# A decoder layer over 16 sequences: SyncE's residual move and zero rows earlier in the loop, two GpSimd waits on VectorE

## The chip, the cores and the metric

The kernel runs on one core of one Trainium2 chip. The metric is the device time of one execution in microseconds; shorter is better. A core has five engines with a queue each: TensorE (PE in the profile; PEld is its weight load), VectorE (DVE), ScalarE (ACT), GpSimd (POOL) and SyncE (SP), which here issues every transfer. Engines run side by side and meet only at semaphores; each takes its own queue strictly in order, and a wait holds up all that stands behind it.

## The reference

Input x has 16 sequences of 256 tokens by 256 channels, the context 16 of 256 by 128, all float32. Three sublayers follow each other, each on the layer norm of x (no scale or shift) and each added to x:

```
x = x + self_attention(norm(x))      # softmax over the query axis, scores / 16
x = x + cross_attention(norm(x), c)  # 16 heads of 16, scores / 4, biases, output projection
x = x + mix(norm(x))                 # token shift, sigmoid gate, squared ReLU
```

In the third one, with p the previous token's row (zero for the first): xr = p + mu_r (x - p), xk = p + mu_k (x - p), r = sigmoid(xr W_r), k = xk W_k, and the output is r times (relu(k) squared) W_v.

## The kernel before

A batch is one sequence: 256 tokens are two tiles of 128 partitions, or 256 channels are two tiles in the transposed form. Sixteen batches run through a software pipeline. For each engine an order is written out by hand as a list of pieces: `FILL` for the start, `ORDER` for the loop body (batches 8 to 15, two passes in each of four turns of a hardware loop, so eight passes), and `DRAIN` for the end. `o_write0@4` in the loop is the first half of the piece o_write for the batch four behind the pass's own. At any time up to six batches are at work in different stages.

To keep precision, a float32 operand of a product is split in a high part (rounded to the matmul's format, by ScalarE) and a low part (full minus high, by VectorE or GpSimd), and a product is three matmuls.

One batch goes through these pieces:

- Self attention: normalisation 1 (`stats1`, `moments1` on VectorE, `rstd1` on GpSimd, `apply1` on VectorE), transposes and products on TensorE, `v_lo` on GpSimd (line 638, tile V) for the low part of the values, the attended product `out` on TensorE (V, PT), and `attended` on VectorE (line 1153), which adds x. When it is done, SyncE may load a later x (`load_x`, line 439). GpSimd's `res_bias` adds the output bias to the sum (x1b), and SyncE's `res_late` (line 511) moves it to x1b_late, since it is needed much later.
- Cross attention: normalisation 2, queries and keys. SyncE stacks their high and low parts in QX and KX (`k_stack`, `q_stack`, line 485, three transfers each). A spare row of each head in QX first holds zeros (`q_zero`, line 494); TensorE's 16 maximum products (`max0` to `max15`, line 988) with that row give scores whose row maxima VectorE takes (`max_take`, line 1167); `turn` transposes the maxima, and SyncE writes them into the spare row (`rows`, line 516). Then the 16 score products (`head0` to `head15`, line 1000) come out with the maximum subtracted, ScalarE takes the exponentials, and TensorE weighs the values (`weigh0` to `weigh3`, line 1015), which also gives the denominators. The results go to DRAM and back in another layout: `o_write0` and `o_write1` (line 525), `den_read` (line 533), `val_read` (544), reciprocals on VectorE (`rec`), `rec_write` (551), `rec_read` (558), and GpSimd divides. `proj` on TensorE is the output projection (w_wo, catT), `projected` on VectorE adds x1b_late (line 1182).
- Mixing: normalisation 3 with `apply3` (line 1115, h<-x,mv,rs; `apply2` has the same line and names), the transpose h3T, GpSimd's `step` (x - p, line 673), VectorE's `mix0` (mixr) and `mix1` (mixk, which shares its memory with act and bears that name in the rows; line 1193), GpSimd's `mix_lo0` and `mix_lo1` (line 678, XR and XK), the gate, key and value products on TensorE, GpSimd's square of the keys (`act_sq`, line 685), `gated`, `last_sum` and SyncE's `store`.

QX, KX and the moved residual have two buffers each, for even and odd batches. Semaphores are monotone counters. Two are touched by the change: LN[3]["s_h"] counts the done `apply3`, and mix_ready[1] the done `mix1`. `q_zero` and `q_stack` of a batch wait until all 16 score products of the batch two before it have been made (score_filled), since those read the same QX; `res_late` waits for the sum x1b and for `projected` of the batch two before.

Of the kernel before, what the change touches and what calls it, by code (L numbers as in the profile page):

```python
# [149 lines left out]

ORDER = {
    "sync": """
        load_c@1 o_write0@4 load_x@0 den_read0@4 val_read0@4 o_write1@4 k_stack1@2 rec_write0@4 den_read1@4
        k_stack0@2 rec_write1@4 rec_read0@4 val_read1@4 rows@3 q_zero@2 rec_read1@4 res_late@3 q_stack0@2
        q_stack1@2 store@5""",
    "gpsimd": """
        step@5 mix_lo0@5 mix_lo1@5 rstd2@2 act_sq@5 act_lo@5 divide0@4 last_sum@5 divide1@4 cat_lo0@4 cat_lo1@4
# [83 lines left out]
def decoder(nc, x, ctx_in, w_query, w_key, w_value, wq, bq, wk, bk, wv, bv, wo, bo, w_r, w_k, w_v, mu_r, mu_k, out):  # L241
    es = ExitStack()
    with es:
# [6 lines left out]
        def sem(name):  # L250
            return es.enter_context(nc.semaphore(name))

        def sems(name, n=2):
            return [sem(f"{name}{i}") for i in range(n)]
# [13 lines left out]
        LN = {}  # L268
# [81 lines left out]
        step_ready, mix_ready, mix_hi, mix_lo = sem("step_ready"), sems("mix_ready"), sems("mix_hi"), sems("mix_lo")  # L350
# [7 lines left out]
        def first(b):  # L358
            return isinstance(b, int) and b == 0
# [249 lines left out]
        def _(pool):  # L609
# [13 lines left out]
            def pad(n):  # L623
                pool.memset(QX[n][:, :, :].bitcast(F32), 0.0)
                pool.memset(KX[n][:, :, :].bitcast(F32), 0.0).then_inc(ready_pad, 1)

            def rstd(n, b):

                ln = LN[n]
                pool.wait_ge(ln["s_mv"], b + 1)  # L630
                pool.tensor_tensor(ln["ve"][:, :], ln["mv"][:, :, 1], eps[:, :], ALU.add).then_inc(ln["s_ve"], 1)  # L631
                pool.wait_ge(ln["s_ve"], b + 1)
                pool.tensor_tensor(ln["rs"][:, :], ln["ve"][:, :], half[:, :], ALU.pow).then_inc(ln["s_rs"], 1)  # L633

            def low_of(full, parts, b, high, done):

                pool.wait_ge(high, b + 1)
                pool.tensor_tensor(parts[:, 1, :, :], full[:, :, :], parts[:, 0, :, :].bitcast(F32), ALU.subtract).then_inc(done, 1)  # L638

            def values(b, n):  # L640

                pool.wait_ge(emptied("vx", b), uses("vx", b))
                if some(NG * (b - 1)):
                    pool.wait_ge(pv_done, NG * (b - 1))
                pool.tensor_tensor(VX[n][:, :, :, 0:DK], vx_full[:, :, :].rearrange("p t (h d) -> p t h d", d=DK),
                                   bv_r[:, :].rearrange("p (h d) -> p h d", d=DK).unsqueeze(1).to_broadcast([P, NT, H, DK]),
                                   ALU.add).then_inc(values_ready, 1)

            def residual_bias(b, n, pair):
                pool.wait_ge(emptied("out", b), uses("out", b))  # L650
                if some(16 * pair):
                    pool.wait_ge(late_moved[n], 16 * pair)
                pool.tensor_tensor(x1b[n][:, :, :], x1[:, :, :], bo_r[:, :].unsqueeze(1).to_broadcast([P, NT, D]),
                                   ALU.add).then_inc(x1b_ready, 1)
# [11 lines left out]
            def divide_low(b, t):  # L666
                pool.wait_ge(cat_hi[t], b + 1)
                pool.tensor_tensor(catT[:, 1, t, :], OD[:, t, :], catT[:, 0, t, :].bitcast(F32), ALU.subtract).then_inc(cat_lo[t], 1)  # L668

            def token_step(b):  # L670

                pool.wait_ge(tail_taken, tail_uses("h3T", b))
                pool.tensor_tensor(step[:, :, :], h3T[:, :, 1:T + 1], h3T[:, :, 0:T], ALU.subtract).then_inc(step_ready, 1)  # L673

            def mix_low(b, n):
                pool.wait_ge(mix_hi[n], b + 1)
                full, parts = ((mixr, XR), (mixk, XK))[n]
                pool.tensor_tensor(parts[:, 1, :, :], full[:, :, :], parts[:, 0, :, :].bitcast(F32),  # L678
                                   ALU.subtract).then_inc(mix_lo[n], 1)
# [17 lines left out]
            def piece(name, k, b, n, pair):  # L697
                if name == "pad":
                    pad(k)
                elif name == "rstd":  # L700
                    rstd(k, b)
                elif name == "v_lo":
                    low_of(v_full, V, b, v_hi, v_split)
                elif name == "values":
                    if first(b):
                        pool.wait_ge(loaded["small"], 16 * 6)
                    values(b, n)
                elif name == "res_bias":
                    residual_bias(b, n, pair)
                elif name == "divide":  # L710
                    divide(b, k)
                elif name == "cat_lo":
                    divide_low(b, k)
                elif name == "step":
                    token_step(b)
                elif name == "mix_lo":
                    mix_low(b, k)
                elif name == "act_sq":
                    key_square(b)
                elif name == "act_lo":  # L720
                    key_low(b)
                elif name == "last_sum":
                    last_sum(b)
# [554 lines left out]
```

## Time and profile before

| what | value |
|---|---|
| median of 3 runs (range) | 624.35 us (620.94 to 627.41) |
| the profiled execution's own time | 622.13 us |
| its span, first to last instruction | 620.3 us |
| busy: TensorE, VectorE, ScalarE, GpSimd | 539.3, 434.6, 337.7, 276.0 us |
| share of the span | 87%, 70%, 54%, 44% |
| chain that ended last | TensorE 38%, DMA 18%, VectorE 17%, SyncE's queue 12% |
| bytes moved | 60.88 MB, mean 98 GB/s |

The busy shares are means over the whole span. In the timelines a row is one instruction, or several alike that follow each other (their number stands behind x); the bracket at a row's end, where there is one, says how long the engine had been idle and what released it. A matmul's end is modelled. For SyncE a row is the issue of a transfer, not the transfer itself.

### The profile page before, as it was taken

The page shows a single profiled execution, that of the slowest core. Times are in us where ns is not written, and L with a number is a line of the kernel's source. Part 1 is how long each engine was busy: PE and PEld are TensorE (multiplying, and loading weights), DVE is VectorE, ACT ScalarE, POOL GpSimd, SP SyncE. Part 2 cuts the span into 40 slices and gives each one's busy share as a digit, 9 for nine tenths or more (in the row PEclk, how much of TensorE's full clock was granted, in tenths as well). Part 3 has the DMA queues.
Part 4 walks back from the last instruction along what each step waited for, and adds up shares of the span by engine and source line. Part 5 has one row for each costly group of instructions (what it writes and reads, how often), then busy time and mean ns, then how long its engine had stood idle before and what let it go on. Part 6 is the DMA issues. An engine that isn't in the chain of part 4 may idle for free.

```text
span 620.3 us, 13545 instructions
## 1 busy us (share of the span) xinstructions
PE 539.3 (87%) x4327; PEld 445.5 (72%) x4327; DVE 434.6 (70%) x923; ACT 337.7 (54%) x684; POOL 276.0 (44%) x320
## 2 busy tenths in 40 slices
PE   7498997989899798989888979889898989798996
PEld 6385766777778577776867768677777686676785
DVE  4178594968877596969697896969696979563320
ACT  3251555657484556666574838465665657454511
POOL 5036113345454446354553535364635553525353
PEclk9699999999999899999999999999999999989999
DMA  5546536462737456462636455565637453612300
GB/s 121 102 90 111 75 87 113 98 118 73 144 61 166 65 113 122 97 132 82 124 71 138 77 115 118 95 120 104 128 85 124 114 97 88 114 36 64 97 26 18
DMA packets 74473, 60.88 MB, mean 98 GB/s; under 512 B 16032, under 2 KB 72384, under 8 KB 74432
## 3 DMA queue, kind: packets, MB, share of 16 engines
q1 hardware_dynamic: 74432, 60.36, 48.3%
q8 instruction: 23, 0.38, 0.3%
q14 instruction: 18, 0.15, 0.1%
HBM read 17.57 MB, written 12.85 MB: 49 GB/s over the span
## 4 chain that ended last, share of the span: by engine, by line
PE 38%; DMA 18%; DVE 17%; SPq 12%; issue 8%; POOL 3%; ACT 3%; DVEq 0%; POOLq 0%; ACTq 0%
PE work L883 9%; PE tailb L883 8%; PE score L1000 6%; DVE mx L1167 6%; DMA hden<-o_dram 5%; PE outb L1015 5%; PE max L988 5%; SPq L485 4%; DMA QX<-QS 3%; DMA QX<-mxT 3%; DVE act L1193 3%; DMA OR<-r_dram 2%; DMA cin<-in_ctx 2%; DMA o_dram<-OU 2%; PE work L891 2%
## 5 line engine op out<-in xcount | busy, mean ns | idle before, releaser
L1167 DVE TENSOR_REDUCE mx<-max 128x2 f32<-128x512 f32 x256 | 166.8, 681 | 13.7 <-PE max L988 11.4
L782 ACT ACTIVATE E<-score 128x512 f32<-128x512 f32 x256 | 144.9, 597 | 44.9 <-PE score L1000 41.4
L988 PE MATMUL max<-KX,QX 128*128 128x512 f32 x256 | 104.5, 442 | 17.9 <-DVE mx L1167 8.8
L1000 PE MATMUL score<-QX,KX 128*128 128x256 f32 x512 | 97.7, 295 | 19.4 <-DMA QX<-mxT 11.2
L1000 PEld LDWEIGHTS score<-QX,KX 128*128 128x128 f32 x512 | 78.0, 191 | 34.1 <-ACT E L782 14.8
L988 PEld LDWEIGHTS max<-KX,QX 128*128 128x128 f32 x256 | 45.6, 189 | 47.7 <-DVE mx L1167 31.8
L1015 PE MATMUL outb<-E,VX 128*32 128x256 f32 x1024 | 67.7, 391 | 0.0
L664 POOL TENSOR_TENSOR OD<-OD,OR 128x256 f32<-128x256 f32 x32 | 23.4, 732 | 73.4 <-DMA OR<-r_dram 48.2
L1015 PEld LDWEIGHTS outb<-E,VX 128*32 128x32 f32 x1024 | 28.0, 111 | 23.5 <-issue 5.9
L685 POOL TENSOR_TENSOR step<-act 128x512 f32<-128x512 f32 x16 | 16.6, 1040 | 63.2 <-ACT act L814 63.2
L1115 DVE SCALAR_TENSOR_TENSOR h<-x,mv,rs 128x256 f32<-128x256 f32 x64 | 39.3, 654 | 5.0 <-POOL rs L633 4.9
L1137 DVE TENSOR_REDUCE nmax<-work 128x2 f32<-128x512 f32 x15 | 10.4, 691 | 42.1 <-PE work L883 42.1
L638 POOL TENSOR_TENSOR V<-v_full,V 128x512 fp32r<-128x512 f32 x16 | 20.5, 1284 | 35.3 <-ACT V L768 35.3
L673 POOL TENSOR_TENSOR step<-h3T 128x512 f32<-128x512 f32 x16 | 16.6, 1041 | 43.7 <-ACT h3T L800 43.7
L678 POOL TENSOR_TENSOR XR<-mixr,XR 128x512 fp32r<-128x512 f32 x16 | 21.4, 1340 | 30.8 <-ACT XR L805 30.8
L633 POOL TENSOR_TENSOR rs<-ve,half 128x2 f32<-128x2 f32 x48 | 33.3, 695 | 3.8
L1182 DVE TENSOR_TENSOR x<-tailb,x1b_late 128x512 f32<-128x512 f32 x16 | 11.1, 692 | 33.6 <-PE tailb L883 33.6
L631 POOL TENSOR_TENSOR ve<-mv,eps 128x2 f32<-128x2 f32 x48 | 9.3, 195 | 51.2 <-DVE mv L1108 51.1
L883 PE MATMUL tailb<-w_wo,catT 128*128 128x256 f32 x192 | 28.0, 299 | 1.9 <-POOL catT L668 1.9
L678 POOL TENSOR_TENSOR XK<-act,XK 128x512 fp32r<-128x512 f32 x16 | 20.5, 1281 | 19.7 <-ACT XK L805 19.7
L883 PE MATMUL tailb<-w_wvf,KA 128*128 128x256 f32 x192 | 26.6, 288 | 2.4 <-POOL KA L690 2.4
L789 ACT ACTIVATE OU<-outb 128x512 f32<-128x512 f32 x32 | 19.2, 599 | 16.5 <-PE outb L1015 16.5
(159 smaller groups left out, 1184.4 us busy)
## 6 DMA issues: line engine op xcount, KB each, us to landing
KX<-KS SPq DMA_DIRECT2D x96, 128.0 KB, 4.1
QX<-QS SPq DMA_DIRECT2D x96, 128.0 KB, 4.6
o_dram<-OU SPq DMA_DIRECT2D x32, 256.0 KB, 2.1
xin<-in_x SPq DMA_DIRECT2D x16, 256.0 KB, 2.8
x1b_late<-x1b SPq DMA_DIRECT2D x16, 256.0 KB, 3.3
OD<-o_dram SPq DMA_DIRECT2D x32, 128.0 KB
OR<-r_dram SPq DMA_DIRECT2D x32, 128.0 KB
out<-ff SPq DMA_DIRECT2D x16, 256.0 KB, 4.1
```

The lines of the kernel that those rows point to most:

```text
L485: sp.dma_start(dst[row:row + DK, heads, :].bitcast(F32), parts[:, par, part, :].bitcast(F32)).then_inc(done, 16)
L633: pool.tensor_tensor(ln["rs"][:, :], ln["ve"][:, :], half[:, :], ALU.pow).then_inc(ln["s_rs"], 1)
L638: pool.tensor_tensor(parts[:, 1, :, :], full[:, :, :], parts[:, 0, :, :].bitcast(F32), ALU.subtract).then_inc(done, 1)
L664: pool.tensor_tensor(OD[:, t, :], OD[:, t, :], OR[:, t, :], ALU.mult).then_inc(cat_ready[t], 1)
L678: pool.tensor_tensor(parts[:, 1, :, :], full[:, :, :], parts[:, 0, :, :].bitcast(F32), ALU.subtract).then_inc(mix_lo[n], 1)
L782: act_e.activation(E[:, h % PB, :], scoreb[h % 2][:, :], ACT.Exp, scale=HEAD_SCALE).then_inc(exp_done, 1)
L883: ins = pe.matmul(dst, lhs[:, a, k, cols_l], rhs[:, b, k, cols_r], start=(k == 0 and i == 0), stop=(k == tiles - 1 and i == 2))
L988: ins = pe.matmul(max_bank(name)[:, :], QX[n][:, i, tile(t)], KX[n][:, i:H:HB, :], start=True, stop=True)
L1000: ins = pe.matmul(scoreb[h % 2][:, T * t:T * (t + 1)], KX[n][:, h, tile(t)], QX[n][:, h % HB, :], start=True, stop=True)
L1015: ins = pe.matmul(outb[VW * j:VW * (j + 1), T * (g % 2):T * (g % 2 + 1)], VX[n][:, t, h, :], E[:, h % PB, T * t:T * (t + 1)], start=(t == ...
L1115: ins = dve.scalar_tensor_tensor(out=ln["h"][:, t, :], in0=src[:, t, :], scalar=ln["mv"][:, t, 0:1], in1=ln["rs"][:, t:t + 1].to_broadcast ...
L1167: dve.tensor_reduce(mx[:, t, i:H:HB], max_bank(name)[:, :].rearrange("p (h k) -> p h k", h=2), AX.X, ALU.max).then_inc(max_taken, 1)
```

## The change

In the loop's order for SyncE `res_late` and `q_zero` now stand right behind `o_write0`; before, `q_zero` stood behind `rows` and `res_late` behind `rec_read1`. The other pieces keep their order. GpSimd's order is the same; in the loop, `v_lo` now first waits for `apply3` of the batch three before its own, and `mix_lo0` also for `mix1` of its own batch. The start and the end of the program are unchanged.

```diff
     "sync": """
-        load_c@1 o_write0@4 load_x@0 den_read0@4 val_read0@4 o_write1@4 k_stack1@2 rec_write0@4 den_read1@4
-        k_stack0@2 rec_write1@4 rec_read0@4 val_read1@4 rows@3 q_zero@2 rec_read1@4 res_late@3 q_stack0@2
+        load_c@1 o_write0@4 res_late@3 q_zero@2 load_x@0 den_read0@4 val_read0@4 o_write1@4 k_stack1@2
+        rec_write0@4 den_read1@4 k_stack0@2 rec_write1@4 rec_read0@4 val_read1@4 rows@3 rec_read1@4 q_stack0@2
         q_stack1@2 store@5""",
...
+            def in_loop(b):
+                return not isinstance(b, int)
+
...
                 elif name == "v_lo":
+                    if in_loop(b):
+                        pool.wait_ge(LN[3]["s_h"], b - 2)
                     low_of(v_full, V, b, v_hi, v_split)
...
                 elif name == "mix_lo":
+                    if in_loop(b) and k == 0:
+                        pool.wait_ge(mix_ready[1], b + 1)
                     mix_low(b, k)
```

SyncE in the loop, behind the first output write (o_dram<-OU): x1b_late<-x1b is the residual's move, QX<-KX the zero rows, xin the load of x. L429 marks instructions that set a register.

```order
 L525 DMA o_dram<-OU 128x2x256
 L429 ISA
+L511 DMA x1b_late<-x1b 128x512
+L429 ISA
+L494 DMA QX<-KX 2x8x256
+L429 ISA
 L439 ISA
 L439 DMA xin<-in_x 128x2x256
```

Both now stand ahead of the load of x and all that follows it.

SyncE in the same pass, behind the rows of maxima (QX<-mxT); OR<-r_dram is the second read of reciprocals, QX<-QS the query stack.

```order
 L516 DMA QX<-mxT 2x8x256
-L494 DMA QX<-KX 2x8x256
-L429 ISA
-L558 DMA OR<-r_dram 128x1x256
-L429 ISA
-L511 DMA x1b_late<-x1b 128x512
+L429 ISA
+L558 DMA OR<-r_dram 128x1x256
 L429 ISA
 L485 DMA QX<-QS 16x8x256 x3
```

Between the rows of maxima and the query stack only the read of reciprocals is left.

GpSimd in the loop, with the semaphores that an instruction waits for, before:

```order
L637 REGISTER_ALU
L638 TENSOR_TENSOR V<-v_full,V 128x512 [waits v_hi]
L672 ISA
L673 TENSOR_TENSOR step<-h3T 128x512 [waits tail_taken]
L678 TENSOR_TENSOR XR<-mixr,XR 128x512 [waits mix_hi0]
L678 TENSOR_TENSOR XK<-act,XK 128x512 [waits mix_hi1]
L631 TENSOR_TENSOR ve<-mv,eps 128x2 [waits ln2_moments]
```

and with the change (lines below 672 of the file move down by 3):

```order
L637 REGISTER_ALU [waits ln3_h]
L638 TENSOR_TENSOR V<-v_full,V 128x512 [waits v_hi]
L672 ISA
L673 TENSOR_TENSOR step<-h3T 128x512 [waits tail_taken]
L681 TENSOR_TENSOR XR<-mixr,XR 128x512 [waits mix_hi0,mix_ready1]
L681 TENSOR_TENSOR XK<-act,XK 128x512 [waits mix_hi1]
L631 TENSOR_TENSOR ve<-mv,eps 128x2 [waits ln2_moments]
```

The order is the same; ln3_h (the done apply3) is waited for ahead of the low part of the values, mix_ready1 (the done mix1) at the low part of the gate's mix.

## Rows read from the trace of the kernel before

**Rows 1.** The page, part 1: busy us, share of the span, instructions.

```profile
span 620.3 us, 13545 instructions
...
PE 539.3 (87%) x4327; PEld 445.5 (72%) x4327; DVE 434.6 (70%) x923; ACT 337.7 (54%) x684; POOL 276.0 (44%) x320
```

**Rows 2.** Timeline, TensorE: start us, length us, work, count, idle before and releaser.

```profile
236.52 0.39 PE L1000 MATMUL score<-QX,KX 128*128 128x256 f32 x1 [0.98 <-DMA QX<-mxT]
...
338.01 0.74 PE L1000 MATMUL score<-QX,KX 128*128 128x256 f32 x4 [0.96 <-DMA QX<-mxT]
...
345.17 1.07 PE L1015 MATMUL outb<-E,VX 128*32 128x256 f32 x16
347.22 0.50 PE L988 MATMUL max<-KX,QX 128*128 128x512 f32 x1 [0.98 <-DMA QX<-QS]
...
352.97 1.68 PE L883 MATMUL work<-V,PT 128*128 128x256 f32 x12
354.49 0.64 PE L1000 MATMUL score<-QX,KX 128*128 128x256 f32 x4
...
358.81 1.59 PE L883 MATMUL tailb<-w_wr,XR 128*128 128x256 f32 x12
...
372.53 0.74 PE L1000 MATMUL score<-QX,KX 128*128 128x256 f32 x4 [1.62 <-DMA QX<-mxT]
...
474.18 0.38 PE L1000 MATMUL score<-QX,KX 128*128 128x256 f32 x1 [1.63 <-DMA QX<-mxT]
```

**Rows 3.** Waits, whole span: who waited for what, total us, times, longest.

```profile
PE max L988 <- DMA QX<-QS: 4.9, 6, 1.0
```

**Rows 4.** Timeline, VectorE, one period.

```profile
344.10 0.69 DVE L1182 TENSOR_TENSOR x<-tailb,x1b_late 128x512 f32<-128x512 f32 x1 [0.58 <-PE tailb L883]
...
347.04 1.88 DVE L1115 SCALAR_TENSOR_TENSOR h<-x,mv,rs 128x256 f32<-128x256 f32 x2 [0.25 <-POOL rs L633]
...
353.64 1.92 DVE L1193 SCALAR_TENSOR_TENSOR act<-step,muk_c,h3T 128x256 f32<-128x256 f32 x2
355.48 0.86 DVE L1153 SCALAR_TENSOR_TENSOR x<-work,rden,xin 128x256 f32<-128x256 f32 x2
...
363.17 0.87 DVE L1115 SCALAR_TENSOR_TENSOR h<-xin,mv,rs 128x256 f32<-128x256 f32 x2
```

**Rows 5.** Timeline, GpSimd, the same period.

```profile
346.97 1.28 POOL L638 TENSOR_TENSOR V<-v_full,V 128x512 fp32r<-128x512 f32 x1
...
353.86 1.41 POOL L678 TENSOR_TENSOR XR<-mixr,XR 128x512 fp32r<-128x512 f32 x1 [1.66 <-ACT XR L805]
...
364.06 1.04 POOL L685 TENSOR_TENSOR step<-act 128x512 f32<-128x512 f32 x1 [4.46 <-ACT act L814]
```

**Rows 6.** By line, VectorE: count, ns min/median/max, first and last start.

```profile
L1153 DVE SCALAR_TENSOR_TENSOR x<-work,rden,xin x30: 466/472/484, 51.2 to 524.7; 128x256 f32<-128x256 f32 x30
...
L1193 DVE SCALAR_TENSOR_TENSOR act<-step,muk_c,h3T x32: 468/477/1525, 116.5 to 604.8; 128x256 f32<-128x256 f32 x32
```

**Rows 7.** Timeline, SyncE's queue: start us, length of the issue us.

```profile
336.24 0.54 SPq L494 DMA_DIRECT2D QX<-KX  x1
336.96 0.63 SPq L558 DMA_DIRECT2D OR<-r_dram  x1
337.86 0.54 SPq L511 DMA_DIRECT2D x1b_late<-x1b  x1
338.64 3.91 SPq L485 DMA_DIRECT2D QX<-QS  x6
...
350.55 0.36 SPq L525 DMA_DIRECT2D o_dram<-OU  x1
356.51 0.38 SPq L439 DMA_DIRECT2D xin<-in_x  x1
...
369.22 0.57 SPq L516 DMA_DIRECT2D QX<-mxT  x1
```

**Rows 8.** Stretch of time: length, busy us by engine, granted clock, DMA share, GB/s.

```profile
350.50:356.50 6.00, 6.00 (x59) 4.96 (x61) 5.71 (x11) 5.28 (x11) 2.45 (x2) 1.00 0.12 44
```

## The prediction

> **What bounds the kernel now.** I read the page's busy line first: in a span of 620.3 us TensorE is busy 87%, VectorE 70%, ScalarE 54% and GpSimd 44% [rows 1]. No engine is full, so the time lies in hand-overs, and the next view is the timeline of TensorE over one run of the loop body. A run begins at the first score matmul (338.01) and the next begins at 372.53; from the first such row of the loop's steady part (236.52) to the last (474.18) there are seven periods, 237.66 us, a mean of 33.95 us [rows 2]. In the shown period two of TensorE's stops matter here: 0.98 us before the first maximum product (347.22), which waits for the query stack's transfers, and 1.62 us before the next score (372.53), which waits for the row of maxima to be moved [rows 2]. The table of waits shows the first kind six times, 4.9 us together [rows 3].
>
> VectorE's timeline of the same stretch shows what makes it late. Two of its steps are long: the third normalisation's apply takes 1.88 us and the key mix 1.92 us [rows 4]. By operation, an unhindered instruction of the mix takes 0.477 us (median), the longest 1.525 us [rows 6]. GpSimd's timeline tells why: its low part of the values runs from 346.97 to 348.25, over the apply that began at 347.04, and its low part of the gate's mix from 353.86 to 355.27, over the key mix that began at 353.64 [rows 4, 5]. Both VectorE steps read two tensors from SBUF.
>
> SyncE's timeline closes the circle. It sits idle from the first output write (350.55, 0.36 long) until the load of x (356.51), which waits for VectorE's attended sum; then it issues without much air to the row of maxima at 369.22, on which the next period's first score waits [rows 2, 7]. So the period is: first score, output projection, apply, maxima and mixes, attended sum, load of x, SyncE's queue, rows of maxima, first score.
>
> **The change, part by part.**
>
> *SyncE.* Behind the rows of maxima two entries disappear ahead of the query stack. Zero rows take from 336.24 to 336.96, 0.72 us, and the residual's move from 337.86 to the stack's first issue at 338.64, 0.78 us [rows 7]. The six stack transfers thus go out 1.50 us earlier. The last of them released the first maximum product at 347.22; 1.50 earlier is 345.72, and TensorE is done with the work before it at 345.17 + 1.07 = 346.24 [rows 2]. The idle 0.98 us goes, and TensorE is 0.98 us earlier from there on. The residual's 256 KB move into a stretch in which the DMA engines are busy for a share of 0.12 [rows 8] and SyncE is idle, so the move costs nothing there: it needs a residual sum and an earlier projection, and the later of the two, VectorE's, ends at 344.10 + 0.69 = 344.79 [rows 4]. If that cover were gone it would cost its 0.78 us of issue.
>
> The zero rows bring a wait with them: all sixteen scores of the batch whose output is just being written. They stand in the queue ahead of the load of x, the reads of denominators and values, the second output write and the key stack. The last scores end at 354.49 + 0.64 = 355.13 [rows 2], so in the timing of before SyncE would stop until then, issue by about 355.9 and still be ahead of 356.51.
>
> *GpSimd, low part of the values.* It now starts when the apply ends. The apply shrinks from 1.88 us to two unhindered instructions; I take 0.88 us for the pair (the attended sum, two instructions of 0.472 us, lasts 0.86 [rows 4, 6]): 1.00 us off VectorE. The low part ends near 347.92 + 0.1 + 1.28 = 349.3; its reader, the attended product, starts at 352.97 [rows 2], or 351.99 when moved up: covered.
>
> *GpSimd, low mix.* It waits for the key mix, whose pair shrinks from 1.92 to 0.88: 1.04 us off VectorE. Begun about 353.7 it ends near 355.0, its reader, the gate product, starts at 358.81 [rows 2]: covered. Queued behind it are the other low mix and the second normalisation's reciprocal root; the former waits for ScalarE anyway. Bounds for these waits: nothing, or the few tenths by which the root could be late for VectorE, which I keep for the range.
>
> The low mix now runs beside the attended sum. That step reads one input from PSUM and one from SBUF and has never been slow: 466 to 484 ns over all 30 instructions [rows 6]. I price it at nothing.
>
> The rows put a collision at 1.00 and 1.04 us (one instruction of 1.525 instead of 0.477 [rows 6]), and my sum goes by that. The Trainium skill, page "SBUF — State Buffer", section "Who interferes with whom", says that a VectorE instruction with two SBUF inputs and a GpSimd one that reads SBUF shut each other out for the whole instruction, whichever issues first; by that a collision could cost up to GpSimd's 1.28 us, and two of them 2.5 us a period instead of 2.04.
>
> *The sum for one period.* VectorE alone would bring the attended sum from 355.48 to 353.44. But it also waits for the attended product, which ends at 352.97 + 1.68 = 354.65 and moves up by the 0.98 to 353.67. So it starts about 353.7 and ends about 354.6, 1.8 us earlier. SyncE is held by the zero rows until 355.13 - 0.98 = 354.15, issues them (0.72) and comes to the load of x at about 354.95, against 356.51: 1.55 us gained. From there to the rows of maxima are 12.71 us [rows 7] in which the change touches nothing, with VectorE's stretch beside it gaining 1.8. So a period gains 1.55 us here; where the idle time before the first maximum is shorter it gains less, and I take 1.45. Seven periods are 10.2 us, the last pass adds about 0.5 for its shorter apply. The start and the end of the program keep their order and their collisions. From the profiled execution's 622.13 us (1.8 more than its span) the forecast is 622.13 - 10.7 = 611.4, said as 611.5. The median of the runs, 624.35, lies 2.2 above that execution, its spread is 620.94 to 627.41.
>
> **Rivals.** *Half of it (0.22).* A wait takes the place of the ones removed: the denominators' read follows the second output write and the key stack, and SyncE's 12.71 us contain its landing. If that landing, or ScalarE's copy for the second output write, doesn't move with SyncE, a period gains only TensorE's mean idle, 4.9 / 6 = 0.8 us [rows 3]: 5.6 us, 616.5. For it: that stretch is a string of transfers. Against: everything in it is issued after the load of x, by the same queue.
>
> *The collision moves (0.05).* GpSimd's square of the keys starts at 364.06 just as the first normalisation's apply, which began at 363.17, is over [rows 4, 5]. Should the square get in first, the apply pays what the other one paid, about 1.0 us a period: 611.5 + 7 = 618.5. Against: the square must gain 0.9 us on VectorE, and both hang on the same reductions. The SBUF page's rule named above, that issue order decides who is shut out, is this rival.
>
> *No gain (0.08).* The moved operations were hidden and the first score's wait of 1.62 us takes up the rest; or the waits land elsewhere in GpSimd's order: about 622.
>
> *Slower (0.05).* The zero rows' wait stops SyncE. Every us by which the last scores come later than the attended sum goes straight to the load of x, the denominators and the rows of maxima. It decides once it exceeds what VectorE gives: the load of x would have to come 2.4 us after 354.95 to be 0.9 us later than now, seven times: 628.5. Against it: the last scores are queued directly behind the attended product on TensorE (354.49 after 352.97).
>
> That the change doesn't do what it says I exclude: the emitted order of both engines shows the waits and the moved entries in the loop, and only there.
>
> **Chances and range.** The likeliest case, both gains, has 0.60 and by itself 608 to 615. 1% of 624.35 is 6.2 us, about what a measurement of this kernel tells from no change; faster means under 618.1. That takes the likeliest case, some 0.13 of the half case and 0.02 of the moved collision: 0.75. Within 1%: 0.20. Slower: 0.05. Low end: VectorE's whole 2.04 us in each of the loop's eight passes, 16.3, gives 605.8, said as 605. High end: the half case plus the 2.2 us by which a median may lie over one execution, and the moved collision: 620.
>
> **What would show it.** In the loop no instruction of the third apply or the key mix over 0.5 us; GpSimd's low values and low mix beginning as those end; no idle time before the first maximum product for the query stack; the load of x about 16.9 us after the first score (18.5 now) and a period of about 32.5 us. A new wait of SyncE for TensorE's scores behind the first output write must end before the attended sum does, or nearly. I would be wrong if the attended sum came earlier while the rows of maxima did not (the half case), if the first normalisation's apply grew to 1.5 us (the moved collision), or if the load of x came later than 18.5 us after the first score (the slower case).

## The result and the profile after

The changed kernel took 619.47 us (median of 20 runs, 614.56 to 624.14) against 624.41 for the kernel before (20 runs beside it, 617.02 to 627.76): a ratio of 0.9926, 95% interval 0.9901 to 0.9951 (ratios leave out runs over 1.5% above the fastest of their kernel, so they are not exactly those of the medians). It is faster, by 4.9 us where 12.85 were forecast (611.5 from 624.35). Two later comparisons of the same two kernels gave 0.9858 and 0.9854 (below), so the gain is 0.5 to 1.9% by their intervals. All of them stay short of the forecast's 2.1%.

The profiled execution took 617.66 us. The page, part 1 (busy us, share of the span, instructions):

```profile
span 615.9 us, 13557 instructions
...
PE 541.4 (88%) x4327; PEld 447.0 (73%) x4327; DVE 420.7 (68%) x923; ACT 337.4 (55%) x684; POOL 275.6 (45%) x320
```

Against [rows 1] only VectorE's busy time moved much, 434.6 to 420.7. That is 13.9 us, and thirteen shortened steps of about 1 us in the seven periods (seven applies; six key mixes, as the one of the first period had not been long) are most of it. The steps that had been long, by line (count, ns min/median/max, first and last start; the first two rows are of the seven periods alone, the third of the whole span):

```profile
L1122 DVE SCALAR_TENSOR_TENSOR h<-x,mv,rs x28: 473/477/485, 250.0 to 458.0; 128x256 f32<-128x256 f32 x28
...
L1200 DVE SCALAR_TENSOR_TENSOR act<-step,muk_c,h3T x14: 473/476/481, 255.6 to 452.8; 128x256 f32<-128x256 f32 x14
...
L1160 DVE SCALAR_TENSOR_TENSOR x<-work,rden,xin x30: 469/475/484, 50.8 to 520.4; 128x256 f32<-128x256 f32 x30
```

No apply and no key mix is over 0.49 us there ([rows 6] had 1.525), and the attended sum is as short as before, though GpSimd's low mix now runs beside it. One period on VectorE and GpSimd, from their timelines (start us, length us, work, idle before and releaser):

```profile
350.36 0.88 DVE L1122 SCALAR_TENSOR_TENSOR h<-x,mv,rs 128x256 f32<-128x256 f32 x2 [0.26 <-POOL rs L633]
...
355.89 0.87 DVE L1200 SCALAR_TENSOR_TENSOR act<-step,muk_c,h3T 128x256 f32<-128x256 f32 x2
356.94 0.88 DVE L1160 SCALAR_TENSOR_TENSOR x<-work,rden,xin 128x256 f32<-128x256 f32 x2 [0.17 <-PE work L890]
```

```profile
351.32 1.28 POOL L638 TENSOR_TENSOR V<-v_full,V 128x512 fp32r<-128x512 f32 x1 [0.99 <-DVE h L1122]
...
356.84 1.29 POOL L681 TENSOR_TENSOR XR<-mixr,XR 128x512 fp32r<-128x512 f32 x1 [2.38 <-DVE act L1200]
```

The low values wait for the apply and the low mix for the key mix, as the releasers say; against [rows 4] apply and mix are 1.00 and 1.05 us shorter. The same period on TensorE, with the first score of the steady part's first and last pass:

```profile
240.22 0.74 PE L1007 MATMUL score<-QX,KX 128*128 128x256 f32 x4 [1.58 <-DMA QX<-mxT]
...
341.43 0.74 PE L1007 MATMUL score<-QX,KX 128*128 128x256 f32 x4 [1.21 <-DMA QX<-mxT]
...
348.48 1.07 PE L1022 MATMUL outb<-E,VX 128*32 128x256 f32 x16
349.48 0.50 PE L995 MATMUL max<-KX,QX 128*128 128x512 f32 x1
...
355.23 1.67 PE L890 MATMUL work<-V,PT 128*128 128x256 f32 x12
356.74 0.64 PE L1007 MATMUL score<-QX,KX 128*128 128x256 f32 x4
...
373.60 0.61 PE L1007 MATMUL score<-QX,KX 128*128 128x256 f32 x3 [1.19 <-DMA QX<-mxT]
...
470.54 0.74 PE L1007 MATMUL score<-QX,KX 128*128 128x256 f32 x4 [1.37 <-DMA QX<-mxT]
```

The first maximum product follows with no idle time, and the period is 373.60 - 341.43 = 32.17 us against the 34.52 of the one shown before [rows 2]. SyncE's queue in that period (start, length of the issue):

```profile
352.81 0.36 SPq L525 DMA_DIRECT2D o_dram<-OU  x1
353.46 0.54 SPq L511 DMA_DIRECT2D x1b_late<-x1b  x1
357.41 0.61 SPq L494 DMA_DIRECT2D QX<-KX  x1
358.48 0.39 SPq L439 DMA_DIRECT2D xin<-in_x  x1
...
371.08 0.57 SPq L516 DMA_DIRECT2D QX<-mxT  x1
```

The zero rows wait for the last scores (end 356.74 + 0.64 = 357.38) and go out at 357.41; the load of x follows 17.05 us after the first score, and 12.60 later come the rows of maxima.

But not every period looks like this. The seven are 33.98, 34.20, 33.03, 32.17, 32.18, 32.17 and 32.58 us, 230.32 in all against 237.66. Four average 32.28, 1.67 below the old mean of 33.95; three average 33.74, only 0.21 below it. And the first score of the steady part came 3.70 us later (240.22; 236.52 in [rows 2]). 3.86 of that is there already one first score earlier (202.14 against 198.28), in code that both kernels share; other profiles have the steady part's first score at 233.1 (the kernel before), 236.7 and 234.3 (the changed kernel), so it is the spread between executions. So 7.34 of the loop - 3.70 + 0.83 behind it = 4.47 = 622.13 - 617.66. One profile is one execution: between two of the kernel before, the seven periods differ by 2.0 us and the stretch behind them by 2.3.

### The profile page after: what moved, and what is told of

Its sections match the earlier page's. It is cut to its first block, busy times and chain, and to the rows that moved or that the text cites. A ratio compares the mean times of both kernels' runs of the same rounds, so it can differ in the third digit from the quotient of the medians.

```text
span 615.9 us, 13557 instructions
## 1 busy us (share of the span) xinstructions
PE 541.4 (88%) x4327; PEld 447.0 (73%) x4327; DVE 420.7 (68%) x923; ACT 337.4 (55%) x684; POOL 275.6 (45%) x320
## 3 DMA queue, kind: packets, MB, share of 16 engines
HBM read 17.57 MB, written 12.85 MB: 49 GB/s over the span
## 4 chain that ended last, share of the span: by engine, by line
PE 43%; DMA 18%; SPq 14%; DVE 10%; issue 8%; POOL 3%; ACT 3%; POOLq 0%; DVEq 0%; ACTq 0%
PE work L890 11%; PE score L1007 9%; DMA hden<-o_dram 8%; PE tailb L890 7%; PE outb L1022 6%; PE max L995 4%; DVE mx L1174 4%; SPq L485 4%; DMA OR<-r_dram 3%; DMA QX<-mxT 3%; DMA cin<-in_ctx 2%; SPq L544 2%; PE work L898 2%; PE tailb L898 1%; SPq L551 1%
## 5 line engine op out<-in xcount | busy, mean ns | idle before, releaser
L1007 PE MATMUL score<-QX,KX 128*128 128x256 f32 x512 | 98.9, 297 | 20.2 <-DMA QX<-mxT 11.9
L1122 DVE SCALAR_TENSOR_TENSOR h<-x,mv,rs 128x256 f32<-128x256 f32 x64 | 31.4, 531 | 5.0 <-POOL rs L633 4.8
L890 PEld LDWEIGHTS tailb<-w_wo,catT 128*128 128x128 f32 x192 | 26.8, 212 | 3.1 <-issue 2.9
L890 PE MATMUL work<-HT,w_m 128*128 128x256 f32 x180 | 25.1, 288 | 3.7 <-DVE HT L1131 3.5
```

The lines of the kernel that those rows point to most:

```text
L890: ins = pe.matmul(dst, lhs[:, a, k, cols_l], rhs[:, b, k, cols_r], start=(k == 0 and i == 0), stop=(k == tiles - 1 and i == 2))
L1007: ins = pe.matmul(scoreb[h % 2][:, T * t:T * (t + 1)], KX[n][:, h, tile(t)], QX[n][:, h % HB, :], start=True, stop=True)
L1122: ins = dve.scalar_tensor_tensor(out=ln["h"][:, t, :], in0=src[:, t, :], scalar=ln["mv"][:, t, 0:1], in1=ln["rs"][:, t:t + 1].to_broadcast ...
```

## Experiments

All were timed in five rounds beside the kernel before on the same chip. "Seven periods" is, in each profile, the time between the first score matmuls of the loop's steady part that [rows 2] measures. "Late" counts, of the eight first scores, those behind which GpSimd's second division (it needs the second read of reciprocals) begins more than 2.4 us later; "half" counts stretches of 3.41 us of TensorE at the 1.2 GHz level behind them.

```
kernel      ratio to before, 95% interval   7 periods  late  half
before      -                                 237.66     0    0
after       0.9926  0.9901 to 0.9951          230.32     3    0
a_again     0.9858  0.9820 to 0.9895          230.54     3    2
a_third     0.9854  0.9809 to 0.9899          232.07     3    0
b_again     0.9984  0.9952 to 1.0016          235.62     0    0
sp_only     0.9966  0.9934 to 0.9997          237.17     2    0
pool_only   0.9953  0.9924 to 0.9982          230.85     0    0
res_only    0.9811  0.9760 to 0.9862          227.44     3    0
zero_only   0.9889  0.9849 to 0.9929          236.35     1    3
zero_apart  0.9853  0.9816 to 0.9889          227.15     0    0
zero_gap    0.9782  0.9708 to 0.9856          228.42     3    1
gap_val     0.9673  0.9624 to 0.9721          220.99     2    0
gap_val2    0.9693  0.9653 to 0.9732          220.60     1    0
gap_nowait  0.9842  0.9803 to 0.9881          229.06     3    0
or_first    1.0146  1.0095 to 1.0198          239.15     0    5
or_warm     1.0002  0.9966 to 1.0037          238.66     0    1
a_warm      0.9900  0.9857 to 0.9942          230.05     3    0
```

**The same kernels again (a_again, a_third, b_again).** No edit; they say how far one comparison can be trusted.

> The changed kernel once more, to see another profiled execution. Theory 1 (the part ahead of the loop differs from execution to execution with the granted clock, and the first score of the loop's steady part, at 240.2 us in the first profile against 236.5 before, is chance): it comes anywhere from 235 to 242 us here, and the seven periods from there take again 228 to 231 us (230.3 in the first profile, 237.7 before). Theory 2 (the change itself makes the entry into the loop late): again near 240 us. The late second division (output projection's sum 6.8 to 7.1 us after the first score instead of 6.0) should show in two or three periods again if it belongs to the change, in none if it was chance. Time 617 to 621 us.

> The changed kernel a third time, beside the following three on one chip. The gain so far was 4.9 us and 8.4 us on two chips. Theory A (the period falls to about 32.2 us but the second read of reciprocals comes late where instruction transfers hit the burst, in the first three periods of the loop's steady part): output projection's sum at 6.0 to 6.2 us after the first score in the later periods, 6.6 to 7.7 in two or three of the first three; seven periods 229 to 231 us; time 5 to 9 us below before. Theory B (the gain is spread evenly and small, the first profile's periods were chance): periods of 33 us all through.

> The kernel before once more, another profiled execution. Theory 1: first score of the steady part anywhere from 235 to 242 us, seven periods within 236 to 239 us. Theory 2: 236 to 237 us. Time 622 to 626 us, ratio 1.

The kernel before against itself gives 0.9984, an interval that holds 1; the changed kernel 0.9858 and 0.9854. The interval of the first comparison does not overlap theirs, while the seven periods of the three profiles agree (230.3 to 232.1). Why the first one showed less is not settled. The late division came back in both, but in a_third mostly in later periods, not in the first three as expected.

**Each half alone (sp_only, pool_only).** sp_only keeps SyncE's new order and drops GpSimd's two waits; pool_only the other way round.

```diff
 sp_only:   -                    if in_loop(b):
            -                        pool.wait_ge(LN[3]["s_h"], b - 2)
            -                    if in_loop(b) and k == 0:
            -                        pool.wait_ge(mix_ready[1], b + 1)
 pool_only: - o_write0@4 res_late@3 q_zero@2 load_x@0 ...  rows@3 rec_read1@4 q_stack0@2
            + o_write0@4 load_x@0 ...  rows@3 q_zero@2 rec_read1@4 res_late@3 q_stack0@2
```

> Only SyncE's move of the two entries, without GpSimd's waits. If the prediction's sum holds part by part: the idle 0.98 us before the first maximum product goes, but VectorE keeps both collisions (apply 1.88, key mix 1.92) and still sets the attended sum, so the load of x gains 0 to 0.3 us a period: 622 to 625 us. If the query stack alone was the limit: 0.8 us a period, 618 to 619 us. If the stack ahead hurts the second division (landing of the second read of reciprocals later): up to 1 us a period worse, 626 to 630 us.

> Only GpSimd's two waits, SyncE's order as before. By the prediction's sum: VectorE gains 2.04 us, but the attended product stays where it is (16.6 us after the first score), so the attended sum starts about 0.8 us earlier: seven periods 5 us less, 619 us; the 0.98 us idle before the first maximum product stays. If the collisions were hidden: no change, 624 us.

Each alone is worth 0.3 to 0.5%; together they gave 0.7 to 1.5%. The single profile of pool_only has seven periods as short as the changed kernel's (230.85), but beside the same runs of before the whole change is 4.8 us faster by medians (609.95 in a_again against 614.74). VectorE's timeline of sp_only shows why SyncE's half alone gives little:

```profile
423.12 1.90 DVE L1193 SCALAR_TENSOR_TENSOR act<-step,muk_c,h3T 128x256 f32<-128x256 f32 x2
424.95 0.87 DVE L1153 SCALAR_TENSOR_TENSOR x<-work,rden,xin 128x256 f32<-128x256 f32 x2
```

The stack's wait is gone, but the blocked mix still holds the attended sum to 17.0 us behind the first score. In pool_only it is the other way: the mixes are short, and the first maximum product waits for the query stack (table of waits):

```profile
PE max L995 <- DMA QX<-QS: 6.7, 7, 1.2
```

**Which of SyncE's moved entries (res_only, zero_only).** res_only moves only the residual and leaves the zero rows behind the rows of maxima; zero_only moves only the zero rows and leaves the residual ahead of the stack. Both keep GpSimd's waits.

```diff
 res_only:  - o_write0@4 res_late@3 q_zero@2 load_x@0 ...  rows@3 rec_read1@4 q_stack0@2
            + o_write0@4 res_late@3 load_x@0 ...  rows@3 q_zero@2 rec_read1@4 q_stack0@2
 zero_only: + o_write0@4 q_zero@2 load_x@0 ...  rows@3 rec_read1@4 res_late@3 q_stack0@2
```

> The changed kernel with the zero rows back behind the rows of maxima; the residual's move stays early. The load of x no longer waits for the last scores: 0.5 us earlier than the changed kernel's 17.05 after the first score. The query stack goes out 0.78 instead of 1.50 us earlier than before, the second read of reciprocals 0.7 later than in the changed kernel. If the zero rows' wait costs the period its 0.5 us: period about 31.8 us, 2 to 3 us faster than the changed kernel. If the later second read matters more: projection's sum at 6.7 us and more in every period, 2 to 5 us slower than the changed kernel.

> The changed kernel with the residual's move back between the second read of reciprocals and the query stack; the zero rows stay early. The stack goes out 0.72 instead of 1.50 us earlier than before. If the early query stack is what delays the second read: late in at most one period, a short idle time before the first maximum product again, period about 32.4 us, as fast as the changed kernel or up to 2 us faster. If any bytes behind that read delay it: late in three periods of eight, 2 to 4 us slower than the changed kernel.

res_only is at least as good as the whole change. Where nothing else is late its load of x goes out 16.55 us behind the first score instead of 17.05, and on average 17.0 instead of 17.5: the zero rows' place cost half a microsecond, where the forecast's sum had put in a quarter (1.8 us gained by VectorE, 1.55 by the load). With the residual back between read and stack (zero_only) only one division is late, but three passes fall to half clock, of which more below, and the seven periods of its profile gain next to nothing. The period of 32.4 us that was expected did not come (33.8 on average); its ratio cannot be told from the changed kernel's later two.

**Why three periods are slow: the read and the stack (zero_apart).** In the changed kernel the slow periods have a late second division. GpSimd's timeline, a slow period (34.20 us) first and then one of 32.17 us:

```profile
277.37 0.74 POOL L664 TENSOR_TENSOR OD<-OD,OR 128x256 f32<-128x256 f32 x1 [2.51 <-issue]
...
343.38 0.74 POOL L664 TENSOR_TENSOR OD<-OD,OR 128x256 f32<-128x256 f32 x1 [1.25 <-issue]
```

and SyncE's reads, stacks and VectorE's sum of the output projection in the same two:

```profile
272.39 0.59 SPq L558 DMA_DIRECT2D OR<-r_dram  x1
273.23 5.70 SPq L485 DMA_DIRECT2D QX<-QS  x6
...
339.63 0.60 SPq L558 DMA_DIRECT2D OR<-r_dram  x1
340.48 3.91 SPq L485 DMA_DIRECT2D QX<-QS  x6
```

```profile
281.32 0.69 DVE L1189 TENSOR_TENSOR x<-tailb,x1b_late 128x512 f32<-128x512 f32 x1 [1.82 <-PE tailb L890]
...
347.41 0.69 DVE L1189 TENSOR_TENSOR x<-tailb,x1b_late 128x512 f32<-128x512 f32 x1 [0.56 <-PE tailb L890]
```

From the read's issue to the division are 4.98 us in the slow period and 3.75 in the other. GpSimd is idle ahead of it, and it is this read that it waits for: in all eight passes the last completion that the trace records of it comes 0.12 or 0.13 us ahead of the division. With the first score at 274.20 and 341.43, the projection's sum comes 7.12 and 5.98 us behind it. That is 1.14 of the 2.03 us by which the slow period is longer. Most of the rest is the next row of maxima, issued at 305.10: it releases its first score 3.30 us later, in the other period 2.52 us later.

```profile
308.40 0.74 PE L1007 MATMUL score<-QX,KX 128*128 128x256 f32 x4 [1.97 <-DMA QX<-mxT]
```

In the three slow periods together the late sum is 2.8 of 4.7 us. In the kernel before, with the residual's 256 KB issued between read and stack, the division came 3.15 behind the read at 336.96 [rows 7]:

```profile
340.11 0.73 POOL L664 TENSOR_TENSOR OD<-OD,OR 128x256 f32<-128x256 f32 x1 [1.36 <-issue]
```

zero_apart puts something between them again, in res_only's order:

```diff
 res_only:   rows@3 q_zero@2 rec_read1@4 q_stack0@2
 zero_apart: rows@3 rec_read1@4 q_zero@2 q_stack0@2
```

> res_only with the zero rows put between the second read of reciprocals and the query stack. Theory (the stack right behind the read makes the read land late): with 0.7 us of issue between them, as with the residual there before, GpSimd's second division stays under 2.4 us after the first score in nearly every period (at most 1 of 7 above; res_only had 3 of 7), and the sum of the projection at 6.0 to 6.3; the read is also issued 0.7 earlier, so the division lies near 1.3 to 1.7. Periods of 32.0, ratio 0.975 to 0.980. Rival (the lateness comes of the time at which the read is issued, of the transfers of instructions or of chance): 2 or more of 7 periods still over 2.4, ratio as res_only's 0.981 or above.

SyncE, GpSimd and VectorE, timelines of zero_apart:

```profile
267.92 0.60 SPq L558 DMA_DIRECT2D OR<-r_dram  x1
268.65 0.56 SPq L494 DMA_DIRECT2D QX<-KX  x1
269.47 4.78 SPq L485 DMA_DIRECT2D QX<-QS  x6
...
270.81 0.74 POOL L664 TENSOR_TENSOR OD<-OD,OR 128x256 f32<-128x256 f32 x1 [0.45 <-issue]
...
275.71 0.69 DVE L1189 TENSOR_TENSOR x<-tailb,x1b_late 128x512 f32<-128x512 f32 x1 [0.56 <-PE tailb L890]
```

The division comes 2.89 us behind the read here (2.85 to 4.40 in the eight passes), never more than 1.9 us behind the first score, and the projection's sum at 5.9 to 6.2 in all eight. This half of the expectation held: with the zero rows between, the read is in time. All profiles say the same: with the residual or the zero rows between read and stack, as in the kernel before, 1 division of 40 is late (the one in zero_only); with nothing between them, 26 of 80 (or_first and or_warm, which issue the read earlier, not counted). The stack is not the whole cause, as gap_val shows below. The other half did not hold. The stack is late again (first maximum products at 8.05 to 8.82 us, waits of 2.2 us in all by its table), and the ratio of 0.985 is no better than res_only's. In both orders one of the two pays, the read or the stack.

**Idle time and half clock (or_first, or_warm, a_warm).** or_first issues the second read ahead of the rows of maxima, so that it cannot be late.

```diff
 - val_read1@4 rows@3 rec_read1@4 q_stack0@2
 + val_read1@4 rec_read1@4 rows@3 q_stack0@2
```

> The changed kernel with the second read of reciprocals ahead of the rows of maxima instead of behind them. The rows go out about 0.85 us later, so a clean period grows from 32.2 to about 33.0 us; the read has that much more time before its division is wanted. If the late output projection (sum at 6.3 to 7.7 us after the first score in 10 of 24 periods of the changed kernel's three profiles) comes from that read's landing among the query stack's transfers: no period of the seven over 6.3, periods even at 33.0, time within 2 us of the changed kernel. If it comes from something else (the first read, the values, ScalarE): late in three or so periods again, and slower than the changed kernel by 5 us.

No division is late, and yet it is slower than the kernel before. The rows of maxima come later, TensorE stands idle for 1.9 to 2.5 us ahead of the first score, and in five of eight passes it works at the 1.2 GHz level right behind it. Stretches of or_first (length, busy us of PE, PEld, DVE, ACT and POOL, then granted clock, DMA share, GB/s); the second has none:

```profile
237.36:240.78 3.42, 3.42 (x18) 3.42 (x18) 0.00 (x0) 1.76 (x5) 2.04 (x4) 0.50 1.10 141
271.80:275.20 3.40, 2.97 (x25) 2.97 (x26) 0.00 (x0) 1.93 (x5) 1.47 (x2) 1.00 1.06 157
```

Behind such a stretch the projection's sum comes at 7.4 to 7.7 us, otherwise at 6.0 to 6.2. or_warm and a_warm fill the idle time with twelve matmuls that nobody reads, in or_first and in the changed kernel:

```diff
-        ... hT@0 value@4 ctxT@0 gT@0 head0@2 head1@2
+        ... hT@0 value@4 ctxT@0 gT@0 warm12@0 head0@2 head1@2
```

> or_first (second read of reciprocals ahead of the rows of maxima) with 12 idle matmuls of 128x256 on TensorE, whose result nobody reads, in the loop between the last matmuls ahead of the scores and the first score. Theory (half clock): in or_first five of seven periods show TensorE at the 1.2 GHz level for 3.41 us right behind the first score, each time after 1.9 to 2.5 us of idle time, and there the output projection's sum comes at 7.4 to 7.7 us instead of 6.0. With the idle time filled those stretches go: sum at 6.0 to 6.2 in every period, periods of 32.9 to 33.6 instead of 34.2 on average, seven periods 4 to 7 us shorter than or_first's 239.2, ratio 1.000 to 1.008 (or_first 1.0146). Rival (the falls of the clock are chance, or come of something else than idle time): they stay, and the filler's columns cost nothing or make it longer: ratio 1.013 to 1.025.

> The changed kernel with the same 12 idle matmuls ahead of the first score. Theory: it loses its stretches at 1.2 GHz in the loop (two of 21 periods in three profiles, 1.5 us each), so hardly more than 0.5 us for seven periods; late second divisions (above 2.4 us after the first score, 7 of 21 periods) stay. Ratio 0.983 to 0.990. Rival (the idle time itself is what holds the output projection's sum back in the late periods): the sum comes at 6.0 to 6.2 everywhere, seven periods 226 to 228 us, ratio 0.975 to 0.982.

or_warm: five stretches become one (behind the first score at 438.56, still 1.94 us of idle time ahead of it), and the ratio goes from 1.0146 to 1.0002, intervals apart. The seven periods of its profile moved by 0.5 us only, against 4 to 7 expected: the projection's sum came 0.64 us earlier a period, as it should, but the rows of maxima took 0.47 longer from issue to first score (3.24 against 2.77). That execution took 622.32 us where the median is 618.69, and or_first's 623.63 where it is 627.96, so the ratio carries the finding. The same stretch behind a first score of or_warm:

```profile
302.90:306.30 3.40, 3.40 (x29) 3.40 (x30) 0.00 (x0) 2.42 (x6) 0.86 (x3) 1.00 1.14 133
```

29 matmuls fit where 18 did. Over all profiles, twelve of the 22 longest stops ahead of a first score (1.76 to 2.51 us) are followed by such a stretch, and none of the shorter ones. a_warm has no such stretch in the loop, and ahead of its first scores hardly any idle time is left, but three of eight divisions are still late and its ratio, 0.990, is no better than the changed kernel's (its rival, 0.975 to 0.982, did not come). So the late division does not come of TensorE's idle time, and in the changed kernel (two stretches in 24 passes of three profiles) half clock is the smaller loss.

**A better place for the zero rows (zero_gap, gap_val, gap_val2, gap_nowait).** SyncE has an idle stretch behind the key stack, until VectorE's second reciprocals are ready. zero_gap puts the zero rows there; gap_val also the second read of values, so that the rows of maxima are issued 0.81 us earlier. gap_nowait is gap_val without GpSimd's waits.

```diff
 after:    o_write0@4 res_late@3 q_zero@2 load_x@0 ...  k_stack0@2 rec_write1@4 rec_read0@4 val_read1@4 rows@3
 zero_gap: o_write0@4 res_late@3 load_x@0 ...  k_stack0@2 q_zero@2 rec_write1@4 rec_read0@4 val_read1@4 rows@3
 gap_val:  o_write0@4 res_late@3 load_x@0 ...  k_stack0@2 q_zero@2 val_read1@4 rec_write1@4 rec_read0@4 rows@3
```

> The changed kernel with the zero rows in SyncE's idle 2.1 us between the key stack's second half and the second write of reciprocals. Nothing stands ahead of the load of x that waits for the last scores. Theory A with the zero rows' wait as one cost: load of x at 16.5 instead of 17.05 us after the first score, the second output write at 18.9 instead of 19.3, period 31.7 to 31.8 us: 2.5 to 3.5 us faster than the changed kernel. If ScalarE's copy for the second output write or the landing of the denominators is the next limit: no difference.

> As the kernel with the zero rows in SyncE's gap, and the second read of values in that gap too, so that the rows of maxima and the second read of reciprocals go out 0.81 us earlier behind the second write of reciprocals. If SyncE's queue sets the rows of maxima, as the sum of the prediction has it: period about 31.0 us, another 0.7 to 0.8 us a period, 5 us over the loop, 8 us faster than the changed kernel. If TensorE or VectorE sets it by now: 0 to 2 us.

> The kernel with zero rows and second read of values in SyncE's gap a second time, to confirm its 0.967: 0.963 to 0.972 of the time before, periods of 31.2 to 31.7 us.

> The same order of SyncE without GpSimd's two waits. If VectorE's collisions set the attended sum as soon as SyncE's queue is shorter (theory of the prediction): the attended sum 17 us after the first score instead of 15.9, period about 32.6 us, 7 to 9 us slower than the kernel with the waits. If the waits bring little beside a better order of SyncE: within 2 us of it.

zero_gap's load of x comes at 16.6 us in the quiet periods, as expected, but three divisions are late, its periods average 32.6 us instead of 31.7, and the interval of its ratio (0.9708 to 0.9856) overlaps the changed kernel's. gap_val beats both kernels, on two chips: 0.9673 and 0.9693, about 20 us. Its periods average 31.6 us (31.0 expected). Its table of waits shows what it took away: the row below was 11.9 us, 9 times, longest 2.0, in the changed kernel.

```profile
PE score L1007 <- DMA QX<-mxT: 2.1, 5, 1.3
```

Its periods are 31.1 to 32.4 us, with no half clock in the loop though two divisions are still late. gap_val also says more of the read. Its rows of one pass, SyncE and GpSimd:

```profile
356.13 0.65 SPq L544 DMA_DIRECT2D OD<-o_dram  x1
...
360.16 0.60 SPq L558 DMA_DIRECT2D OR<-r_dram  x1
361.00 3.93 SPq L485 DMA_DIRECT2D QX<-QS  x6
...
363.09 0.73 POOL L664 TENSOR_TENSOR OD<-OD,OR 128x256 f32<-128x256 f32 x1 [0.30 <-issue]
```

The stack stands right behind the read here too, yet the division comes 2.93 us behind it, and 2.85 to 3.54 in the 16 passes of gap_val and gap_val2 (3.32 to 5.75 in 24 of the changed kernel, 3.61 to 5.86 in 8 of zero_gap). The one move between zero_gap and gap_val is that of the second read of values (OD<-o_dram). In gap_val it is issued some 4 us ahead of the read of reciprocals and its last recorded completion comes 0.2 us ahead of that read's issue; in the changed kernel it is issued 1.55 us ahead and completes 1.5 to 2.1 us behind the read's issue. So most of the long reads came where both stood close, the values ahead and the stack behind, and moving either away shortened them.

Without GpSimd's waits 1.5% of the gain is lost again (0.9842), with the attended sum at 16.8 to 17.7 us behind the first score instead of 15.7 to 16.5 in gap_val2: the waits are worth more once SyncE is out of the way.

## Why the prediction fell short

- **Collisions: right, also in size.** 1.00 and 1.04 us a period were forecast, 1.00 and 1.05 measured in the period shown. The applies are short in all seven periods; the key mix had been long in six of them only, where the sum took it for all seven. The bound of up to 1.28 us that I had drawn from the Trainium skill's page "SBUF — State Buffer", section "Who interferes with whom", was not reached: the two steps gave back what their rows showed. GpSimd's low mix beside the attended sum cost nothing, as priced, and the moved collision did not come.
- **Query stack 1.50 us earlier, 0.98 of idle time gone: right.** The wait is gone from the loop.
- **Load of x and period: right where nothing disturbs.** 17.05 us for 16.9; from there to the rows 12.60 for 12.71; four periods of 32.28 for 32.5. That includes the zero rows' wait: it does stop SyncE, for the 0.5 us that res_only gives back against 0.25 in the sum, and stays far from the slower case.
- **"The six stack transfers thus go out 1.50 us earlier", at no price: wrong, and the largest step missed.** I counted what the earlier stack frees and not what it is issued behind. With the residual's move gone, the six stack transfers follow the second read of reciprocals directly. In 9 of 24 passes of three profiles GpSimd's division is late by about 1 us (2.6 to 3.2 us behind the first score instead of 1.7 to 2.2) and the projection's sum with it, 0.33 us on average over the 21 periods of three profiles: 2.3 us in seven. The three periods of the changed kernel's profile that have it gain 0.2 instead of 1.67, in part for the next bullet's reason. zero_apart shows that the place behind the read matters: with the zero rows in between, 0 of 8. gap_val shows that it is not enough by itself: with the values read earlier the read is short though the stack follows directly. My half case had the denominators' read as the landing that might spoil it; it was the reciprocals', in another place, and it strikes some periods rather than taking half of each.
- **From the load of x to the rows 12.71 us, untouched: right, but what comes behind was left out.** TensorE's idle time ahead of the first score grows, from a mean of 1.06 us (two profiles of the kernel before, longest 1.68) to 1.45 (three of the changed kernel, longest 2.39). From the issue of the rows to the first score it is 2.85 us on average instead of 2.71, which is 0.9 us in seven periods. In some passes the 1.2 GHz level follows, 1.4 us on the projection's sum each. That it comes of idle time is borne out by or_first and or_warm; in the changed kernel it struck two of 24 passes.
- **The term "1.45 a period, seven periods 10.2"** measured 7.34 in this profile (4 x 1.67 + 3 x 0.21) and 5.7 as the mean of three profiles against two of the kernel before (236.64 - 230.98). By stretches of the period, in these means: projection's sum 0.33 us later, from there to the load of x 1.23 sooner, from there to the rows 0.04 sooner, from the rows to the first score 0.13 later, together 0.81 sooner a period for 1.45. The load of x thus came 0.90 us sooner behind the first score, where the sum had 1.55. The last pass was taken at 0.5 and gave 0.83, within the spread of that stretch.
- **The base: wrong by 2.2 us.** The sum says 10.7 us; I took it from an execution 2.2 us below the median, and the result is compared with that median. 2.2 of the 12.85 us were never worked out. Taken from 624.35 the same sum gives 613.6.

Not settled: why the read lands late in some passes and not in others with the same queue order, and why the rows of maxima sometimes take 0.8 us longer to reach their first score; instruction transfers appear only in the loop's first three periods and cannot be the only cause, as a_third has late divisions behind first scores at 399.71 and 433.58 too.

## What to carry to other kernels

When a transfer is moved out of a queue, ask not only who gets to go earlier but whom it had kept apart: a short read whose result is waited for was late in 26 of 80 passes when a burst of transfers followed it directly, and took longest while an earlier read was still landing ahead of it. A moved transfer belongs into an idle stretch of the issuing engine where it waits for nothing: behind the key stack the zero rows made it a gain of 2.2% (interval 1.4 to 2.9), and with the read of values beside them 3.1 to 3.3%, against 0.7 to 1.5% at the place that brought a wait; only the second is clear of it. Work a gain out as a difference and take it from the number that it will be compared with.

## What the runs showed of the hardware

- The second read of reciprocals, 128 KB, took 2.87 to 3.55 us from issue to its reader with a transfer of 256 KB between it and six of 128 KB on the same queue (16 passes of the kernel before), 2.85 to 4.40 with one of 16 KB between (8 of zero_apart), and 3.32 to 5.75 with the six directly behind it (24 of the changed kernel); with these directly behind but an earlier read already landed, 2.85 to 3.54 (16 of gap_val and gap_val2).
- TensorE fell to the 1.2 GHz level for 3.41 us after idle times of 1.76 to 2.51 us ahead of a period's first work, in twelve passes and not in ten others with as much idle time (2.39 us in a_third without); with twelve idle matmuls ahead, one pass of or_warm had it instead of five of or_first.
- The start of the program, with the same code, differed by up to 6.5 us between executions: the same score began at 195.68 us in b_again, at 198.28 in the first profile of that kernel, at 202.14 in the changed kernel's.
